# TensorE's filler products shared out anew among the first steps of an eight-core transformer block

**Profile.** How to read it: one execution, slowest core, us unless ns; L and a number is a source line. 1 busy time by engine, 2 the same in 40 slices (tenths; PEclk the granted TensorE clock), 3 DMA queues, 4 the chain that set the end, 5 groups by cost and what they waited for, 6 DMA issues and landing times.

```text
span 51.5 us, 1141 instructions; the slowest of 8 cores (50.0 to 51.5 us)
## 1 busy us (share of the span) xinstructions
PE 46.0 (89%) x347; PEld 42.1 (82%) x347; DVE 39.5 (77%) x157; ACT 30.4 (59%) x73; POOL 25.4 (49%) x50
## 2 busy tenths in 40 slices
PE   4999999799999999999999999999999999996000
PEld 3665379599998998899999989999999999995000
DVE  0045709999999999699997993977999089899930
ACT  0394807696968999979257677483357925800000
POOL 5807180973899000270084969530534892965100
PEclk9999999999999999999999999999999999999998
DMA  0696896000000000000000000000000000006131
GB/s 0 141 267 158 214 272 223 0 0 0 0 13 6 0 0 6 0 0 0 0 0 0 0 13 0 0 0 0 0 0 0 0 6 13 0 1 201 43 111 51
DMA packets 2598, 2.24 MB, mean 44 GB/s; under 512 B 288, under 2 KB 2336, under 8 KB 2592
## 3 DMA queue, kind: packets, MB, share of 16 engines
q1 hardware_dynamic: 1728, 1.57, 11.4%
q10 hardware_dynamic: 864, 0.59, 3.9%
HBM read 1.64 MB, written 0.52 MB: 42 GB/s over the span
## 4 chain that ended last, share of the span: by engine, by line
PE 83%; DVE 8%; ACT 4%; issue 1%
PE psum L440 16%; PE psum L473 10%; PE psum L265 9%; PE psum L267 9%; PE psum L266 9%; PE psum L429 8%; DVE spikes L910 7%; PE psum L319 7%; PE psum L323 6%; PE psum L404 3%; PE psum L448 2%; PE psum L387 2%; ACT z L609 1%; DVE y_out L917 1%; PE psum L329 1%; ACT key_h L614 1%
## 5 line engine op out<-in xcount | busy, mean ns | idle before, releaser
L910 DVE SCALAR_TENSOR_TENSOR spikes<-psum,spikes 128x128 f32<-128x128 f32 x40 | 8.9, 282 | 1.6 <-PE psum L473 1.3
L440 PE MATMUL psum<-values,probs_t 128*128 128x128 f32 x72 | 9.3, 276 | 0.0
L440 PEld LDWEIGHTS psum<-values,probs_t 128*128 128x128 f32 x72 | 8.6, 192 | 0.2 <-issue 0.2
L473 PE MATMUL psum<-wproj_sb,act 128*128 128x128 f32 x64 | 7.6, 275 | 0.0
L473 PEld LDWEIGHTS psum<-wproj_sb,act 128*128 128x128 f32 x64 | 7.4, 192 | 0.0
L662 ACT ACTIVATE relu<-psum 128x512 f32<-128x512 f32 x8 | 4.6, 597 | 3.5 <-PE psum L267 3.2
L633 ACT ACTIVATE probs<-logits,neg_max 128x128 f32<-128x128 f32 (+7 forms) x8 | 6.2, 770 | 0.8 <-DVE neg_max L848 0.8
L848 DVE CUSTOM_DVE_ANT_0 logits<-psum,mask 128x128 f32<-128x128 f32 (+7 forms) x8 | 5.7, 737 | 0.0
L265 PE MATMUL psum<-h_h,wfc_h 128*128 128x256 f32 x16 | 4.9, 303 | 0.0
L429 PE MATMUL psum<-ident,probs 128*128 128x128 f32 x36 | 4.7, 272 | 0.0
L267 PE MATMUL psum<-h_h,wfc_l 128*128 128x256 f32 x16 | 4.5, 282 | 0.0
(11 more groups left out here) (119 smaller groups left out, 111.3 us busy)
## 6 DMA issues: line engine op xcount, KB each, us to landing
x_in<-x SPq DMA_DIRECT2D x4, 128.0 KB, 4.0
out<-y_out SPq DMA_DIRECT2D x5, 64.0 KB, 1.8
wfc_sb<-w_fc_t SPq DMA_DIRECT2D x1, 256.0 KB, 5.7
wproj_sb<-w_proj_t SPq DMA_DIRECT2D x1, 256.0 KB, 5.8
mod_b_sb<-w_mod_b SPq DMA_DIRECT2D x1, 192.0 KB, 5.1
out<-y_out ACTq DMA_DIRECT2D x3, 64.0 KB, 1.7
qk_sb<-w_qk ACTq DMA_DIRECT2D x1, 129.5 KB, 2.8
mod_a_sb<-w_mod_a ACTq DMA_DIRECT2D x1, 128.0 KB, 3.5
```

The lines of the kernel that those rows point to most:

```text
L440: last = mm(dst[:, 0:D], probs_t[t][:, k, :], values[:, k, :], start=k == 0, stop=k == t)
L473: last = mm(dst[:, i * P:(i + 1) * P], act2[c][:, j, own], wproj_sb[:, j, :], start=j == 0, stop=j == NF - 1)
L910: v.scalar_tensor_tensor(spikes[:, own, :], src, thetas[n], spikes[:, own, :], ALU.is_gt, ALU.add)\
```

**Old kernel.**

| | before |
|---|---|
| time, median of 3 runs (lowest to highest) | 53.25 us (53.13 to 53.37) |
| the profiled execution's own time | 53.32 us |
| its span on the slowest core (core 3) | 51.5 us |
| spans of cores 0 to 7 | 50.7, 50.0, 51.2, 51.5, 51.0, 50.6, 50.3, 50.4 us |
| TensorE busy | 46.0 us (89%) |
| VectorE, ScalarE, GpSimd busy | 39.5, 30.4, 25.4 us |
| share of the chain that ended last | TensorE 83%, VectorE 8%, ScalarE 4% |

**Task.**

```
sa, ca, ga, sb, cb, gb = split(silu(c) @ wmod, 6)
ga = sign(ga) * max(|ga|, 0.25);  gb = sign(gb) * max(|gb|, 0.25)
h = layernorm(x) * (1 + ca) + sa
q, k, v = h @ Wq.T + bq, h @ Wk.T + bk, h @ Wv.T + bv
x = x + ga * softmax(causal(q @ k.T) / sqrt(128)) @ v
h = layernorm(x) * (1 + cb) + sb
y = square(relu(h @ W_fc.T)) @ W_proj.T
x = x + gb * spikes(y)          # count of spikes in 5 steps / 5
```

**Change tried.** Of the fillers behind the weight product five are left of eight. The one behind the modulation is gone. One stays behind the transposes of chunk 0, and there is a new one behind the gate rows and a new one behind the bias of Q, so there are eight in all instead of ten.

```diff
             warm_up(15)
             q_weight()
-            keep_busy(8)
+            keep_busy(5)
             modulation_a()
-            keep_busy(1)
             t1(0)
             keep_busy(1)
             gate_a_rows()
+            keep_busy(1)
             q_bias_column()
+            keep_busy(1)
             bias_rows()
             t1(1)
             modulation_b()
```

**Forecast.** The prediction took the slowest core, core 3, to set the time, its chain running through the eight fillers and then TensorE almost without a break. 53.25 - 0.6 = 52.65 us, taken as 52.7 us; range 52.3 to 53.4 us.

**Effect.** The kernel became faster by 0.9%, about half a microsecond. Medians are of all executions; ratios leave out those in which the chip was in a second, slower state, so a median and a ratio can disagree.

A forecast was written before the change was run, and what follows sets the result against it.

The forecast's parts named there:

- the fillers delayed the modulation on cores at the lower clock: On core 3, the eight fillers behind the weight product (2.84 us, ending at 7.39 us) delay the modulation, not waiting for data.
- the modulation would follow the fifth filler, partly at the lower clock, and bring the slowest core 0.6 us: Behind the weight product, five fillers end near 6.70 us instead of 7.39 us; the modulation and all behind come 0.6 us earlier.
- cores with an early clock gain little: Before chunk 1's normalisation, cores whose clock rose early gain less, core 1's shifts leading by only 0.1 us; 1 us to spare.
- the other filler edits are free: The filler behind the modulation was off the chain; three later ones fit TensorE's 0.36 us idle before chunk 1's transposes.
- The other side, clock lost through gaps: Gaps around modulation and gate rows keep a core's lower clock some 3 us longer, costing about 1 us: 53.7 us; slower 0.15.

**Why the prediction was right, and which of its steps was not.**

**What gained the time.** The three fillers fewer ahead of the modulation carry the gain: on cores at the lower clock (1.2 GHz), where fillers start 0.43 us apart, eight of them delayed the modulation, and five no longer do. With all eight there and every other edit of the change kept, the kernel took 53.32 us, a ratio of 1.0016 (0.9982 to 1.005) to before, against 0.991 (0.9889 to 0.993) for the whole change: without this edit there is no gain. The prediction named this cause, gave 52.7 us, and 52.76 us was measured.

**That the fillers delayed the modulation on cores at the lower clock.** Right. Before, the modulation came 2.52, 3.31 and 2.98 us after the weight product on the three cores whose fillers ran 0.43 us apart for long (2, 3 and 4), and 2.0 to 2.2 us after it on the others. With the change it came 2.07 to 2.10 us after it on all eight cores.

**That the modulation would follow the fifth filler, partly at the lower clock, and bring the slowest core 0.6 us.** This is the step that failed, though the sum came out. In the profile after, the modulation waits for VectorE's read of the weight product in the same PSUM bank and starts 0.1 us after that read. On seven of the eight cores the fillers had ended before; on core 7, with the lower clock almost to the end of them, both ended together. Without any filler it started 2.1 us after the weight product too, and on a core with a bank of its own for it 1.3 us after it. From the weight product to the transposes of chunk 1 the slowest core of before needed 6.17 us and the slowest one after, core 5, 4.86 us: 1.31 us less, not 0.6 us. The time did not fall by so much because the prediction took the slowest core of before to stay the slowest, and another one was. The weight product started 0.89 us later on core 5 after (4.59 us) than on core 3 before (3.70 us), and the rest behind the transposes was some 0.3 us shorter (41.35 against 41.63 us), which gives the two spans, 50.8 and 51.5 us. In these two executions the errors nearly cancelled, and when the weights arrive differs from one execution to the next, so that 0.5 us was measured near the forecast 0.6 us is in part luck.

A core that runs all five fillers at the lower clock does follow the fifth filler, at 2.25 to 2.34 us. Three such cores (one in the kernel without the later fillers, two in the one with the other bank) needed 5.11 to 5.19 us to the transposes of chunk 1, a fourth with late gate weights 5.28 us, and a fifth, which stayed at the lower clock until about 9.7 us, 6.14 us.

**That cores with an early clock gain little.** Right: before, those five cores needed 4.77 to 5.05 us from the weight product to the transposes of chunk 1; with the change all eight cores need 4.84 to 5.16 us. The floor is not TensorE's. Chunk 0's transposes wait for ScalarE's normalised rows, which come 2.7 us after the weight product, and chunk 1's normalisation waits for ScalarE's copies of the key and, at nearly the same moment, for VectorE's and GpSimd's statistics. With the modulation in a bank of its own it came 0.8 us earlier on one core, whose transposes of chunk 1 still came at 4.83 us, and the time was 52.73 us.

**That the other filler edits are free.** Mostly right. With the filler behind the modulation left in, both transposes kept their places on a core whose clock rose in time (2.70 and 4.86 us); on one at the lower clock through all five fillers chunk 0's came at 3.00 us, where three such cores without that filler had 2.72 to 2.80 us. The two new ones are hidden in the wait for chunk 1's rows, except on a core whose gate weights come late, where these fillers stand in front of the transposes: gate rows at 7.46 us, transposes at 8.91 us on such a core after the change, 8.18 and 9.29 us on one without these two fillers, so 1.45 against 1.11 us. The core of the changed kernel was not its slowest (50.4 of 50.8 us).

**The other side, clock lost through gaps.** It was given 15% and priced at about 1 us over before (53.7 us). The changed kernel's median and profile do not show it, but it is near and its price was too low. With five fillers and every other edit undone, one core of an execution of 54.37 us was at the lower clock until about 9.7 us. With no filler behind the weight product TensorE idled for 1.3 us, five of the eight cores were at the lower clock until about 15 to 17 us, and the kernel took 56.69 us, a ratio of 1.0679 (1.0582 to 1.0776). With three fillers it was 55.5 us, three of eight cores at the lower clock past 10 us. What separates three from five is not shown: on a core that stayed low with three, the last of them, at 0.43 us each, ended only about 0.25 us before the modulation (5.04 + 3 x 0.43 against 6.58 us), and of two cores at the higher clock with equal fillers and idle stretches of 0.97 and 0.96 us one fell and the other did not. The Trainium skill says in "TensorE: Matmul & The Clock Gate", Part 1: The HAM clock gate, that the lower clock is the default and that activity releases it, with a transition that varies from run to run. The traces agree: the same eight fillers ran 0.21 us apart on core 1 and 0.43 us apart on core 3 of one execution, and idle stretches of 1.33 us were followed by up to ten microseconds at the lower clock.

**What stays open.** The change with five fillers alone measured 0.9946 (0.9896 to 0.9996) and the change without its two late fillers 0.995 (0.9892 to 1.0008). Both intervals include the 0.991 of the whole change. That the late fillers add a few tenths of a microsecond, by holding up the clock or otherwise, is neither shown nor excluded. Over 54 us took five of ten executions with five fillers alone, three of ten without the late ones, three of ten with all eight and four of 25 of the kernel before beside them, and one of 22 of the changed kernel, which ran at another time: too few, and too far apart, to say that the late fillers make such executions rarer.

**What to carry to other kernels.**

Filler work is worth just as much as the gap that it fills: take what starts the next real product (here the read of a bank, 2.1 us after the weight product) and stop the fillers there at the lower clock's pace, not at the higher one's. Taking away more bought nothing here and cost some cores the clock for up to 10 us. In a kernel whose time is that of its slowest core, compare distances between two events within each core; the gain of the slowest core counts only down to the next one.

**What the runs showed of the hardware that was not expected.**

- The column of the granted clock did not show the lower level. In the kernel before it read 1.0 for core 3 from 4.5 to 6 us, where fillers of 512 columns came 0.43 us apart (1.2 GHz); later ones came 0.21 us apart (2.4 GHz). It did show a fall: without fillers the three cores that had been at the higher clock and fell (1, 2 and 6) read 0.53 to 0.66 from 8 to 12 us, and the five that had not risen yet read 1.0 there, though their products were as slow. The pace of equal products is the better witness.
- After a short idle stretch TensorE did not come back soon although it was then busy without a pause: without fillers core 5 was busy in all of the 8 us from 8 to 16 us and rose only at about 16.7 us. Core 1 was at the higher clock at 6.1 us, after the idle stretch, and fell at about 8.4 us while it was working.
- VectorE's 128x128 product of two SBUF tiles (gate_a) took 0.29 us or up to 0.85 us. In all eight profiles it was the long form on every core where GpSimd's key_l had started before it, as on core 6 of the kernel without the two late fillers, and 0.29 us on every other; on core 7 of the changed kernel gate_a started first:

```profile
9.13 0.73 POOL L1068 TENSOR_TENSOR key_l<-key,key_h 128x256 fp32r<-128x256 f32 x1
9.35 0.65 DVE L772 SCALAR_TENSOR_TENSOR gate_a<-size_a,sign_a 128x128 f32<-128x128 f32 x1
```

```profile
8.72 0.29 DVE L774 SCALAR_TENSOR_TENSOR gate_a<-size_a,sign_a 128x128 f32<-128x128 f32 x1
8.90 0.73 POOL L1070 TENSOR_TENSOR key_l<-key,key_h 128x256 fp32r<-128x256 f32 x1
```

  In the first, 9.35 + 0.65 us is 0.14 us after the end of key_l. The values and the transposes of chunk 2 wait behind it. What it costs is seen between core 0 of before and core 0 of the changed kernel, both with the gate rows 3.49 us after the weight product: gate_a took 0.81 us on the first and 0.29 us on the second, and from the transposes of chunk 1 to the end they took 42.0 and 41.3 us. On cores at the higher clock it happened only where TensorE waited for the gate weights. Late gate weights lengthen that part by themselves too: core 7 of before took 41.8 us with a gate_a of 0.29 us. The Trainium skill says in "SBUF — State Buffer", section "SBUF: two separate sides", that a VectorE operation with two SBUF inputs and a GpSimd operation that reads SBUF take a shared pair of ports in turn, and the one that starts first holds it for its whole length. These rows agree.
